# First-pass blocks 2 to 5 turned in squares by VectorE and DMA instead of by TensorE

## What was changed

Blocks 2 to 5 no longer pass through `sums`, TensorE and `ps_turn`. VectorE transposes each of their PSUM banks in 32x32 squares into the part of `x_raw` that holds no more needed x (units 50 to 53). GpSimd issues a DMA that writes the result to DRAM, and four DMAs that read it back so that each partition holds one row in pieces of 128 channels (512 bytes). At units 60, 62, 64 and 66 ScalarE scales the four tiles into `y_full` and rounds them to `y_hi`, and VectorE subtracts to get `y_lo`. Rows within a moved block come in another order, and the host lays out `a_rows` and `evals` in that order. Blocks 0 and 1 are turned by TensorE after units 52 and 55, block 6 after unit 58 and block 7 after unit 64. `x_turned`, which is loaded into `x_raw`, comes at units 70, 86, 102 and 118 instead of 60 to 63.

```diff
 WARM = 8
 HALF = W // 2
 X_PARTS = 4
+MOVED = range(2, 6)
+Q = 32
 EPS = 1e-5
 T_MIN = 1e-8
-def build(nc, x, x_turned, a_wide, a_cols, a_rows, evals, t, out):
+def build(nc, x, x_turned, a_wide, a_cols, a_rows, evals, t, spectra, out):
     ctx = ExitStack()
     with ctx:
         def sb(name, shape, dt=F32):
...
         def turned_after(b):
-            return HEAD + 2 * b if b <= WIDE else (b + 1) * PER_BLOCK
+            if b < MOVED.start:
+                return HEAD + T + SPLIT * b
+            return PHASE - WIDE if b == WIDE else (b + 1) * PER_BLOCK
+
+        def turns(b):
+
+            return b + 1 if b < MOVED.start else b + 1 - len(MOVED)
+
+        def moves(b):
+
+            return b - MOVED.start + 1
+
+        def squares_due(u):
+
+            return [b for b in MOVED if HEAD + SPLIT - 2 + moves(b) == u]
+
+        def moved_due(u):
+
+            return [b for b in MOVED if PHASE - WIDE + 2 * moves(b) == u]
+
+        def spec(b):
+
+            return x_raw[:, b * W:(b + 1) * W]
         def due(u, lag):
-            return [b for b in range(2 * BLOCKS) if turned_after(b) + lag == u]
+            return [b for b in range(2 * BLOCKS) if b not in MOVED and turned_after(b) + lag == u]
         block = ctx.enter_context(nc.Block())
...
             def load_x_turned(n):
-                sp.wait_ge(x_lo_ready, len(X_ENDS) - 1)
+                sp.wait_ge(y_full_ready, len(MOVED))
                 part = slice(n * N // X_PARTS, (n + 1) * N // X_PARTS)
                 sp.dma_start(x_raw[:, part], x_turned[:, part]).then_inc(x_turned_loaded, 16)
...
                     sp.dma_start(raw[:, u % RAW, cols(u, h)], source(u, h)).then_inc(raw_loaded[u % RAW][h], 16)
                 for n in x_due(1) if u == 0 else x_due(u + 2):
                     load_x(n)
-                if u >= PHASE - T and u < PHASE - T + X_PARTS:
-                    load_x_turned(u - PHASE + T)
+                if u >= PHASE + RAW and (u - PHASE - RAW) % (2 * PER_BLOCK) == 0 and u < PHASE + RAW + X_PARTS * 2 * PER_BLOCK:
+                    load_x_turned((u - PHASE - RAW) // (2 * PER_BLOCK))
                 if u == 20:
                     sp.dma_start(coef[:], evals).then_inc(evals_loaded, 16)
                     sp.dma_start(t_col[:], t.rearrange("(a b) -> a b", a=1).to_broadcast([P, 1]))\
...
             def take_sums(b):
                 act.wait_ge(lo_used, last_unit(b) + 1)
-                if b >= 2:
-                    act.wait_ge(turned, b - 1)
+                if turns(b) > 2:
+                    act.wait_ge(turned, turns(b) - 2)
                 nc.scalar.activation(sums[:, b % 2], ps_acc[:, bank(b)], ACT.Copy).then_inc(sums_ready, 1)
+            def round_moved_y(b):
+
+                act.wait_ge(spec_loaded[b % 2], 16 * T * (moves(b) + 1 >> 1))
+                if moves(b) > 2:
+                    act.wait_ge(moved_lo_ready, moves(b) - 2)
+                by_tile = spec(b).rearrange("p (q m c) -> p m q c", m=T, c=Q)
+                for m in range(T):
+                    k = b * T + m
+                    y = nc.scalar.activation(y_full[:, b % 2, m * C:(m + 1) * C].rearrange("p (q c) -> p q c", c=Q),
+                                             by_tile[:, m], ACT.Copy, scale=coef[:, k:k + 1])
+                y.then_inc(y_full_ready, 1)
+                act.wait_ge(y_full_ready, moves(b))
+                nc.scalar.activation(y_hi[:, b * W:(b + 1) * W], y_full[:, b % 2], ACT.Copy).then_inc(moved_hi_ready, 1)
+
             def round_y(b):
-                act.wait_ge(turned, b + 1)
+                act.wait_ge(turned, turns(b))
                 act.wait_ge(coef_ready, 1)
                 for m in range(T):
                     k = b * T + m
...
                 for b in due(u, SPLIT - 1):
                     if b < BLOCKS:
                         take_sums(b)
+                for b in moved_due(u):
+                    round_moved_y(b)
                 for b in due(u, SPLIT):
                     if b < BLOCKS:
                         round_y(b)
...
             nc.gpsimd.affine_select(out=ident[:], in_=ident[:], compare_op=ALU.not_equal, fill=1.0, base=0,
                                     pattern=[[-1, P]], channel_multiplier=1).then_inc(identity_ready, 1)
+            def write_squares(b):
+
+                pool.wait_ge(squares_ready, moves(b))
+                nc.gpsimd.dma_start(spectra[moves(b) - 1], spec(b)).then_inc(spectra_written[b % 2], 16)
+
+            def read_rows(b):
+
+                pool.wait_ge(spectra_written[b % 2], 16 * (moves(b) + 1 >> 1))
+                by_quarter = spectra[moves(b) - 1].rearrange("(q k) (a e) -> a k q e", k=Q, e=C)
+                for a in range(T):
+                    nc.gpsimd.dma_start(spec(b)[a * Q:(a + 1) * Q].rearrange("k (q e) -> k q e", e=C), by_quarter[a])\
+                        .then_inc(spec_loaded[b % 2], 16)
+
+            write_squares(MOVED[0])
+            write_squares(MOVED[1])
+            for b in MOVED:
+                read_rows(b)
+                if b + 2 in MOVED:
+                    write_squares(b + 2)
+
         @block.vector
         def _(dve):
             def low_x(n):
...
                                             a_hi[:, u % SPLIT, span(u, h)].bitcast(F32), ALU.subtract)\
                         .then_inc(lo_ready, 1)
+            def turn_squares(b):
+
+                dve.wait_ge(lo_used, HEAD)
+                if moves(b) == 1:
+                    dve.wait_ge(x_lo_ready, len(X_ENDS) - 1)
+                nc.vector.transpose(spec(b), ps_acc[:, b]).then_inc(squares_ready, 1)
+
+            def low_moved_y(b):
+
+                dve.wait_ge(moved_hi_ready, moves(b))
+                part = slice(b * W, (b + 1) * W)
+                nc.vector.tensor_tensor(y_lo[:, part], y_full[:, b % 2], y_hi[:, part].bitcast(F32), ALU.subtract)\
+                    .then_inc(moved_lo_ready, 1)
+
             def low_y(b):
-                dve.wait_ge(y_hi_ready, b + 1)
+                dve.wait_ge(y_hi_ready, turns(b))
                 for m in range(T):
                     k = b * T + m
                     y = nc.vector.scalar_tensor_tensor(out=y_lo[:, k * C:(k + 1) * C], in0=ps_turn[:, m],
...
                 b = BLOCKS + g
                 dve.wait_ge(lo_used, last_unit(b) + 1)
-                dve.wait_ge(turned, b - 1)
-                if g == 0:
-                    dve.wait_ge(x_turned_loaded, 16 * X_PARTS)
+                dve.wait_ge(turned, turns(b) - 2)
+                if g % 2 == 0:
+                    dve.wait_ge(x_turned_loaded, 16 * (g // 2 + 1))
                 nc.vector.tensor_tensor(sums[:, b % 2], ps_acc[:, bank(b)], x_raw[:, g * W:(g + 1) * W], ALU.add)\
                     .then_inc(added, 1)
...
                 b, at = 2 * BLOCKS - 1, (BLOCKS - 1) * W
                 dve.wait_ge(half_used, 1)
-                dve.wait_ge(turned, b - 1)
+                dve.wait_ge(turned, turns(b) - 2)
                 nc.vector.tensor_tensor(sums[:, b % 2, :HALF], ps_acc[:, bank(b), :HALF], x_raw[:, at:at + HALF], ALU.add)\
                     .then_inc(added, 1)
                 nc.vector.tensor_tensor(part_sums[:], ps_acc[:, bank(b), HALF:], x_raw[:, at + HALF:at + W], ALU.add)\
...
             def row_stats(g):
-                dve.wait_ge(turned, BLOCKS + g + 1)
+                dve.wait_ge(turned, turns(BLOCKS + g))
                 if g >= 1:
                     dve.wait_ge(mean_ready, g)
                 for m in range(T):
...
                 g = BLOCKS - 1
                 add_first_half()
-                dve.wait_ge(turned, 2 * BLOCKS)
+                dve.wait_ge(turned, turns(2 * BLOCKS - 1))
                 dve.wait_ge(mean_ready, g)
                 dve.wait_ge(normed, g)
                 first_stats()
...
                     dve.wait_ge(t_loaded, 16)
                     nc.vector.tensor_scalar(neg_t[:], t_col[:], T_MIN, -1.0, ALU.max, ALU.mult)\
                         .then_inc(neg_t_ready, 1)
+                for b in squares_due(u):
+                    turn_squares(b)
                 for b in due(u, SPLIT - 1):
                     if b >= BLOCKS:
                         add_x(b - BLOCKS)
+                for b in moved_due(u):
+                    low_moved_y(b)
                 for b in due(u, SPLIT):
                     if b < BLOCKS:
                         low_y(b)
...
             def turn(b):
                 if b < BLOCKS:
-                    pe.wait_ge(sums_ready, b + 1)
+                    pe.wait_ge(sums_ready, turns(b))
                 else:
                     pe.wait_ge(added, b - BLOCKS + 1)
                 if 1 <= b <= BLOCKS:
-                    pe.wait_ge(y_lo_ready, b)
+                    pe.wait_ge(y_lo_ready, turns(b) - 1)
                 elif b > BLOCKS:
                     pe.wait_ge(normed, b - BLOCKS)
                 for m in range(T):
...
                 if q == 0 and b >= BLOCKS + 2:
                     pe.wait_ge(added, b - BLOCKS - 1)
```

(25 more changed lines are left out.)

## The program it belongs to

```python
def f(x, adj, evals, t):                 # x 4096x128, adj 4096x4096, all float32
    coefs = exp(-evals * max(t[0], 1e-8))[:, None]
    x_spec = einsum('nk,nc->kc', adj, x)              # first pass
    out = einsum('nk,kc->nc', adj, coefs * x_spec)    # second pass
    return layernorm(x + out)                         # over the 128 channels, eps 1e-5
```

## Baseline

| | |
|---|---|
| time, median of 3 (lowest to highest) | 373.31 us (373.18 to 373.43) |
| profiled execution: own time, span | 372.92 us, 371.1 us |
| TensorE matmul busy | 363.0 us (98%) |
| VectorE, ScalarE, GpSimd busy | 331.7 us (89%), 271.6 us (73%), 0.7 us (0%) |
| granted TensorE clock over the span | 1.0 |
| DMA | 140.82 MB, mean 379 GB/s |
| chain that ended last | PE 78%, DMA 14%, DVE 3%, SP queue 2%, ACT 1% |

### One profiled run, no edit

How to read it: one execution, slowest core, us unless ns; L and a number is a source line. 1 busy time by engine, 2 the same in 40 slices (tenths; PEclk the granted TensorE clock), 3 DMA queues, 4 the chain that set the end, 5 groups by cost and what they waited for, 6 DMA issues and landing times.

```text
span 371.1 us, 4386 instructions
## 1 busy us (share of the span) xinstructions
PE 363.0 (98%) x1628; PEld 298.5 (80%) x1628; DVE 331.7 (89%) x319; ACT 271.6 (73%) x224; POOL 0.7 (0%) x6
## 2 busy tenths in 40 slices
PE   8899999999999999999999999999999999999995
PEld 6688788878888888888888888888888888888884
DVE  4899889799889987999989998999989999998984
ACT  5887777788687777898977786776776776776751
POOL 0000000000000000000000000000000000000000
PEclk9999999999999999999999999999999999999999
DMA  7999999999999999999999999999999999999800
GB/s 238 414 409 411 420 421 411 420 423 421 421 421 419 421 422 420 405 369 423 421 419 413 415 366 392 414 319 428 371 412 404 375 408 333 391 416 335 369 34 28
DMA packets 23781, 140.82 MB, mean 379 GB/s; under 512 B 2896, under 2 KB 3536, under 8 KB 8912
## 3 DMA queue, kind: packets, MB, share of 16 engines
q1 hardware_dynamic: 23616, 140.47, 94.6%
q10 hardware_dynamic: 144, 0.07, 0.1%
HBM read 138.43 MB, written 2.10 MB: 379 GB/s over the span
## 4 chain that ended last, share of the span: by engine, by line
PE 78%; DMA 14%; DVE 3%; SPq 2%; ACT 1%; issue 0%; ACTq 0%
PE ps_acc L586 25%; PE ps_acc L594 25%; PE ps_acc L583 25%; DMA raw<-in_a_wide 14%; DVE a_lo L358 2%; SPq L232 2%; PE ps_turn L537 2%; ACT a_hi L261 1%; PE ps_acc L544 1%; SPq L201 0%; DVE x_lo L350 0%; DVE stat L405 0%; DVE mean_var L451 0%; DVE sums L400 0%; ACT rows L312 0%
## 5 line engine op out<-in xcount | busy, mean ns | idle before, releaser
L358 DVE TENSOR_TENSOR a_lo<-raw,a_hi 128x2048 fp32r<-128x2048 f32 (+2 forms) x162 | 293.8, 1840 | 29.1 <-ACT a_hi L261 27.3
L261 ACT ACTIVATE a_hi<-raw 128x2048 fp32r<-128x2048 f32 (+2 forms) x162 | 250.2, 1559 | 71.8 <-PE ps_acc L586 40.7
L583 PE MATMUL ps_acc<-a_hi,x_hi 128*128 128x512 f32 x256 | 101.5, 396 | 2.6 <-ACT a_hi L261 2.6
L586 PE MATMUL ps_acc<-a_hi,x_lo 128*128 128x512 f32 x256 | 100.2, 392 | 0.1
L583 PE MATMUL ps_acc<-a_hi,y_hi 128*128 128x512 f32 x252 | 98.9, 392 | 0.0
L586 PE MATMUL ps_acc<-a_hi,y_lo 128*128 128x512 f32 x252 | 98.1, 389 | 0.0
L594 PE MATMUL ps_acc<-a_lo,x_hi 128*128 128x512 f32 x256 | 69.2, 390 | 0.0
L594 PE MATMUL ps_acc<-a_lo,y_hi 128*128 128x512 f32 x252 | 67.4, 389 | 0.0
L583 PEld LDWEIGHTS ps_acc<-a_hi,x_hi 128*128 128x128 f32 x256 | 48.3, 189 | 14.8 <-issue 3.8
L594 PEld LDWEIGHTS ps_acc<-a_lo,x_hi 128*128 128x128 f32 x256 | 47.8, 188 | 10.8 <-DVE a_lo L358 0.7
L586 PEld LDWEIGHTS ps_acc<-a_hi,x_lo 128*128 128x128 f32 x256 | 48.4, 189 | 10.0 <-DVE x_lo L350 0.4
(11 more groups left out here) (41 smaller groups left out, 43.3 us busy)
## 6 DMA issues: line engine op xcount, KB each, us to landing
raw<-in_a_rows SPq DMA_DIRECT2D x64, 1024.0 KB, 8.3
raw<-in_a_wide SPq DMA_DIRECT2D x36, 1024.0 KB, 12.1
raw<-in_a_cols SPq DMA_DIRECT2D x16, 1024.0 KB, 10.5
raw<-in_a_wide SPq DMA_DIRECT2D x22, 512.0 KB, 12.5
x_raw<-in_x_turned SPq DMA_DIRECT2D x4, 512.0 KB, 10.9
out<-rows SPq DMA_DIRECT2D x7, 256.0 KB, 7.1
raw<-in_a_wide SPq DMA_DIRECT2D x4, 256.0 KB, 3.5
x_raw<-in_x SPq DMA_DIRECT2D x2, 512.0 KB, 13.1
```

Source lines behind the costliest of these rows:

```text
L261: nc.scalar.activation(a_hi[:, u % SPLIT, span(u, h)], raw[:, u % RAW, span(u, h)], ACT.Copy)\
L358: nc.vector.tensor_tensor(a_lo[:, u % SPLIT, span(u, h)], raw[:, u % RAW, span(u, h)], a_hi[:, u % SPLIT, span(u, h)].bitcast(F32), ALU.su ...
L583: nc.tensor.matmul(acc, side_hi[:, tile], part, start=k == 0, stop=False)
L586: mm = nc.tensor.matmul(acc, side_lo[:, tile], part, start=False, stop=False)
```

## On the chip

The kernel needs nearly the same time, 0.29% more.

| | before | changed |
|---|---|---|
| time, median of 16 (lowest to highest) | 372.50 us (372.18 to 373.43) | 373.84 us (373.10 to 374.62) |
| ratio, 95% interval | | 1.0029 (1.0022 to 1.0036) |
| profiled execution: own time, span | 372.92 us, 371.1 us | 374.0 us, 372.2 us |

The change makes the kernel slower by 0.29% (0.22 to 0.36%), about 1.1 us (the two medians lie 1.3 us apart), where I had forecast 1.9 us less work for TensorE and nearly all of it as gain.

A forecast was written before the change was run, and what follows sets the result against it. The prediction took TensorE to bound the stretch where the change acts. From 373.3 us it took off 1.9 us for four turns and added 0.2 us for a stall, giving 371.6 us, with a range of 371.1 to 373.2 us.

The forecast's parts named there:

- Four turns at 0.48 us, 1.9 us off TensorE: One block's four transposes cost TensorE about 0.48 us; four of eight such turns go, taking 1.9 us off.
- The trip's 2.1 MB "take the place that the 2.1 MB of x_turned leave": The DRAM path's roughly 2.1 MB replace the 2.1 MB of x_turned loads, which move from this stretch to later.
- The ten units between the squares and their first use hide the trip's latency: The path through DRAM has about ten units, some 27 us, before the squares' first use, so it was expected hidden.
- The estimates for VectorE's and ScalarE's work on a moved block: VectorE gains a transpose and a subtraction, about 0.6 us each; ScalarE gains four tile scalings and a rounding, about 1.85 us.
- ScalarE's work packed into units 60 to 66 uses up its lead of 4 us and costs 0.2 us, at most 1 us: Some 26.5 us of ScalarE against 22.7 of TensorE nearly uses the lead near unit 67; TensorE may stall, 0.2 us summed.
- The other side as it was named: Strided scalings or 512-byte packets cost twice; TensorE waits 3.5 us at the seam, giving 374.9 us; slower by over 0.2%: 0.12.

## Afterwards

### Why the prediction was wrong

The prediction was 371.6 us (371.1 to 373.2) with 0.77 on faster; the kernel took 373.84 us against 372.50 us before, slower by 0.29%. It started from 373.3 us, the median of three executions, where sixteen gave 372.50 us; that start was 0.8 us too high, which hides part of the miss.

**The main cause.** Each moved block is read back from DRAM by four DMAs that land on 32 partitions each. While those sixteen narrow DMAs were under way, the DMA engines moved 345 GB/s from 150 to 180 us, where 420 GB/s were to be had with the same bytes read by one DMA over all 128 partitions for a block. That is (420 - 345) x 30 us = 2.25 MB, more than two raw units, that didn't arrive. ScalarE waited for units up to 2.57 us and lost its lead. TensorE lost 3.4 us between units 58 and 68 (31.58 us for ten units that take 28.16 us where nothing starves it), against 1.9 us that four turns less had spared it. With four DMAs for a block of the same 64 KB in the same 512-byte pieces, each over all 128 partitions, the kernel took 371.02 us, the rate was 407 GB/s and the ten units took 28.93 us. So the narrowness makes most of the loss, and the count at most the 0.8 us that stay.

**Four turns at 0.48 us, 1.9 us off TensorE: right.** With the trip through DRAM left out the kernel took 370.56 us, 0.9943 of before (0.9926 to 0.9959). That is 1.5 to 2.8 us, and 1.9 us lies in it. TensorE's units follow each other at 2.72 us, and those with a turn at 3.2 us, wherever nothing starves it.

**The trip's 2.1 MB "take the place that the 2.1 MB of x_turned leave": this step failed.** The prediction put the transfers through DRAM at nothing, since as many bytes of `x_turned` left the same stretch: it set bytes equal to bytes. The rate from 150 to 180 us fell from 401 GB/s, with x_turned's loads in it, to 345 GB/s. The bytes themselves were harmless: with the write alone the kernel took 370.79 us, and with write and wide read 370.67 us, at 420 GB/s.

**The ten units between the squares and their first use hide the trip's latency: right.** A read issued by GpSimd landed in 5.5 to 10.5 us, the last was issued at 168.1 us, and its block was first touched at 189.80 us. ScalarE never waited for it. The trip did harm as traffic, not as a wait: what ScalarE waited for is the raw loads.

**The estimates for VectorE's and ScalarE's work on a moved block: right in size.** A transpose on VectorE took 0.71 us and a subtraction 0.69 us against 0.6 us each; a moved block took ScalarE 1.26 + 0.63 = 1.9 us against 1.85 us.

**ScalarE's work packed into units 60 to 66 uses up its lead of 4 us and costs 0.2 us, at most 1 us: right alone, wrong in company.** The sum behind it was 26.5 us of ScalarE against 22.7 us of TensorE. From its own rows eight units give 26.2 against 22.2 us, with one turn and not two between them, and the same conclusion. The two waits of ScalarE that were given for its lead (1.60 and 0.76 us) do not show 4 us, but the lead was enough. Without the trip ScalarE was busy for 9.97 and 9.94 of 10 us from 170 to 190 us, and TensorE was not idle. With the trip kept and ScalarE's work for a moved block cut from 1.9 to 0.7 us, the kernel took 372.88 us, about 1.0 us less. So the packing adds about 1 us to the loss, and it does so only in company of the slow loads.

**The other side as it was named.** The prediction did name short pieces and a wait of 3.5 us at the seam between the passes; TensorE's loss measured 3.4 us and lies there. The size is met by luck, as the cause was another: it put the wait down to the 512-byte pieces or to ScalarE's strided scalings. The scalings cost what was forecast, and the pieces are the smaller part. In narrow DMAs, rows of 2048 bytes instead gave 373.09 us, not faster than the kernel before (0.01 to 0.24% slower); in wide ones the short pieces cost about 0.5 us (371.20 against 370.67 us). And a chance of 0.12 was too little for a stretch in which the DMA share before already stood at 1.00 over 30 us: with the engines full, a transfer that lowers their rate takes loads away.

The Trainium skill, "SBUF — State Buffer", section "Door 1: The DMA port swizzle", says that the rate of a DMA depends on how many of 16 ports of SBUF its partitions reach, and that 32 partitions starting at 0 reach eight of them. The runs agree in direction. A read of 64 KB landed after 7.6 or 7.2 us in the median on 32 partitions and after 6.0 us on 128, and the total rate was 345 and 364 GB/s against 406 to 420 GB/s. That it is the ports by which narrow DMAs hold up the wide loads beside them was not measured apart. The places in DRAM that a DMA reads are not the cause: four narrow reads for a block in rows of 2048 bytes and four wide ones in 512-byte pieces read the same 64 KB runs of it, DMA by DMA, and took 373.09 and 371.02 us.

### What to carry to other kernels

Where loads already fill the DMA engines, price an added transfer by the shape of its ends and not by its bytes: four DMAs of 64 KB on 32 partitions each (373.84 us) cost more than four of 64 KB (371.02 us) or one of 256 KB (370.67 us) on 128, and the loads beside them paid for it. If the layout asks for quarters, look for a form in which every DMA touches all partitions. The wide reads here bring the blocks back unturned or in another order; whether a wide form exists that gives the right layout, no run shows. And price two burdens on one helper together: the lead that hides a packed stretch of work is the lead that a late load takes away.

### What the runs showed of the hardware

The DMA share does not show the loss: it was 1.02 at 345 GB/s and 1.02 at 420 GB/s. So a share of one does not say that the engines move what they could; the GB/s have to be read beside it.

Narrow DMAs cost the others more than their own size. Sixteen of them, 1.05 MB in all, took 75 GB/s off the total for 30 us, 2.25 MB; of this 1.68 MB remained when they were in rows of 2048 bytes, (420 - 364) x 30 us.
